# Four filler products ahead of the value projection, and a new order of small work in the first attention step

## The diff under test

Two filler products (128 columns of weights, 512 moving columns) go in front of `result(6)` and two behind `pick(7)`. In the first attention step the high parts of unit 0's probabilities are taken ahead of the rotation of head `nxt + 2` instead of behind it, the results of unit 0 ahead of the rotation of `nxt + 3`, and the splits of the weight chunks stand at other places between them; the number of splits is the same. VectorE's list is changed to match. Steps 1 to 7 are unchanged.

```diff
--- before.py
+++ after.py
@@ -60,6 +60,7 @@
 DVE_ROWS = tuple(k for k in range(NCHK) if k not in POOL_ROWS)
 EARLY_SPLITS = 2
 WARM = (12, 3, 3, 7, 1, 4, 5, 4)
+LATE_FILL = (2, 2)
 GAP = 5824 + 1024
 GRAIN, LINE, OFFSET = 32, 128, 64
 MAGIC = 12582912.0
@@ -855,11 +856,15 @@
             result(5)
             pick(3)
             pick(4)
+            pe.wait_ge(left_parts, LEFT_COUNT[-1])
+            fill(LATE_FILL[0], 1)
             result(6)
             result(7)
             pick(5)
             pick(6)
             pick(7)
+            pe.wait_ge(row_dve, len(DVE_ROWS))
+            fill(LATE_FILL[1], 0)
 
     return emit
 
@@ -1370,20 +1375,19 @@
                     rotate(nxt + 1)
                     split()
                     exps(1)
+                    probs_high(0)
                     rotate(nxt + 2)
-                    probs_high(0)
                     split()
-                    split()
+                    attn_high(0)
                     rotate(nxt + 3)
-                    attn_high(0)
-                    split()
                     split()
                     rotate(nxt + 4)
                     probs_high(1)
                     split()
+                    split()
                     attn_high(1)
-                    for _ in range(GQ - 3):
-                        split()
+                    split()
+                    split()
                     continue
 
                 split()
@@ -1615,23 +1619,22 @@
                     split()
                     roped(nxt + 1)
                     inverse(1)
+                    probs_low(0)
                     cosine_part(nxt + 2)
-                    probs_low(0)
-                    split()
                     roped(nxt + 2)
                     split()
+                    attn_low(0)
                     cosine_part(nxt + 3)
-                    attn_low(0)
+                    split()
                     roped(nxt + 3)
-                    split()
-                    split()
                     cosine_part(nxt + 4)
                     probs_low(1)
                     roped(nxt + 4)
                     split()
+                    split()
                     attn_low(1)
-                    for _ in range(GQ - 3):
-                        split()
+                    split()
+                    split()
                     continue
 
                 maxima(u)
```

## What the kernel has to compute

```python
h = s4d_kernel(log_dt, x, B, inv_A_real, A_imag, 1024)     # (16, 128, 1024), float32
h = h + attn(layernorm(h))                                 # 32 heads of 128, 8 key/value heads, causal
h = h + out + upd                                          # of layernorm(h)

# s4d_kernel: C from x, (16, 128, 64 states)
K = 2.0 * einsum('chn,hnl->chl', Cc, exp(dtA[:, :, None] * arange(1024))).real
# attn
q, k, v = h @ wq.T, h @ wk.T, h @ wv.T                     # then rotary on q and k
probs = softmax(q @ k.T / sqrt(128) + causal)
attn = (probs @ v) @ wo.T
# feed-forward with 16 experts of rank 16
out = h @ W.T + bias
upd = einsum('ebsr,eor,e->bso', einsum('bsd,erd->ebsr', h, A), Bf, coeffs * scales)
```

## Baseline

| | |
|---|---|
| time, median of 2 runs | 352.49 us (344.09 and 360.88) |
| the profiled execution's own time | 343.76 us |
| its span, slowest core (4) | 342.0 us, granted clock 0.995 |
| core 0 | 341.6 us, granted clock 0.989 |
| core 6 | 341.7 us, granted clock 0.995 |
| core 2, the fastest | 338.0 us, granted clock 1.000 |
| core 0, clock in 20 to 30 us and in 30 to 40 us | 0.85 and 0.81 |
| TensorE busy | 329.5 us (96%) |
| VectorE, ScalarE, GpSimd busy | 241.2 (71%), 211.2 (62%), 93.4 (27%) us |
| TensorE's share of the chain that ended last | 89% |

### Its profile

The page is one execution under the profiler, slowest core; times in us unless marked ns, Lnnn a source line. Parts: engine busy times, 40 slices in busy tenths (PEclk is TensorE's granted clock), DMA queues, the critical chain, the costliest instruction groups (busy, mean ns, idle before and its releaser), DMA issues.

```text
span 342.0 us, 6604 instructions; the slowest of 8 cores (338.0 to 342.0 us)
## 1 busy us (share of the span) xinstructions
PE 329.5 (96%) x2593; PEld 289.9 (85%) x2593; DVE 241.2 (71%) x385; ACT 211.2 (62%) x404; POOL 93.4 (27%) x111
## 2 busy tenths in 40 slices
PE   6999879999989999999999999999999999999996
PEld 6656658899987998899899899989989987778984
DVE  5869957587685589378568937937874867789913
ACT  4898584185893488188549718826864847668410
POOL 1879981022232141043024005202301312000000
PEclk9999989999999999999999999999999999999999
DMA  6980089977347235634733643672464353672303
GB/s 137 244 240 8 4 215 282 249 252 243 115 130 240 82 105 184 247 119 134 234 129 124 189 183 123 182 253 72 164 214 157 97 159 125 206 242 62 106 2 123
DMA packets 16863, 54.51 MB, mean 159 GB/s; under 512 B 2112, under 2 KB 3776, under 8 KB 16832
## 3 DMA queue, kind: packets, MB, share of 16 engines
q1 hardware_dynamic: 16016, 51.46, 48.6%
q0 software_dynamic: 816, 2.62, 2.5%
HBM read 50.93 MB, written 2.10 MB: 155 GB/s over the span
## 4 chain that ended last, share of the span: by engine, by line
PE 89%; ACT 4%; DVE 2%; issue 2%; DMA 1%; DVEq 0%; ACTq 0%
PE acc L1027 11%; PE acc L1025 11%; PE acc L1026 11%; PE proj L1025 10%; PE proj L1027 10%; PE proj L1026 10%; PE score L1150 4%; PE acc L1105 2%; PE acc L1109 2%; PE acc L1106 2%; PE pair L774 2%; PE turn L1159 2%; PE pair L808 2%; PE pair L801 2%; PE pair L815 1%
## 5 line engine op out<-in xcount | busy, mean ns | idle before, releaser
L1439 DVE TENSOR_TENSOR wl<-raw,wh 128x1024 fp32r<-128x1024 f32 x90 | 108.1, 1220 | 16.2 <-ACT wh L1253 15.8
L1253 ACT ACTIVATE wh<-raw 128x1024 fp32r<-128x1024 f32 x90 | 93.2, 1055 | 23.6 <-PE acc L1027 17.8
L1025 PE MATMUL proj<-xh,wh 128*128 128x256 f32 x336 | 95.8, 285 | 0.0
L1026 PE MATMUL proj<-xl,wh 128*128 128x256 f32 x336 | 93.5, 278 | 0.0
L1027 PE MATMUL proj<-xh,wl 128*128 128x256 f32 x336 | 93.5, 278 | 0.0
L1026 PEld LDWEIGHTS proj<-xl,wh 128*128 128x128 f32 x336 | 63.4, 189 | 0.4
L1025 PEld LDWEIGHTS proj<-xh,wh 128*128 128x128 f32 x336 | 63.2, 188 | 0.4
L1027 PEld LDWEIGHTS proj<-xh,wl 128*128 128x128 f32 x336 | 63.4, 189 | 0.0
L1320 ACT ACTIVATE prob<-prob,stat 128x128 f32<-128x128 f32 x64 | 25.0, 391 | 50.4 <-DVE stat L1543 50.4
L981 POOL TENSOR_TENSOR rot<-rot,sin_by 128x256 f32<-128x256 f32 x40 | 34.8, 871 | 59.7 <-ACT rot L1314 59.5
L1025 PE MATMUL acc<-wh,oh 128*128 128x512 f32 x128 | 51.0, 399 | 0.0
(11 more groups left out here) (224 smaller groups left out, 505.4 us busy)
## 6 DMA issues: line engine op xcount, KB each, us to landing
raw<-in_stream SPq DMA_DIRECT2D x92, 512.0 KB, 4.7
qsc<-qsc SPq DMA_DIRECT2D x4, 256.0 KB, 5.0
h_rows<-hx POOLq DMA_DIRECT2D x8, 128.0 KB, 4.9
h<-h_rows POOLq DMA_DIRECT2D x2, 512.0 KB, 12.2
out<-h SPq DMA_DIRECT2D x3, 256.0 KB, 2.1
bias<-in_bias POOLq DMA_DIRECT2D x1, 512.0 KB, 14.8
out<-h SPq DMA_DIRECT2D x2, 128.0 KB, 1.9
steps<-in_steps SPq DMA_DIRECT2D x1, 192.0 KB, 4.6
```

The source lines that it names most:

```text
L1025: mm(out, wah, bh, start=start, stop=False)
L1026: mm(out, wah, bl, start=False, stop=False)
L1253: nc.scalar.activation(dst, src, ACT.Copy).then_inc(done, 1)
L1439: v.tensor_tensor(dst, src, hi.bitcast(F32), ALU.subtract).then_inc(done, 1)
```

## Timing with the edit

The kernel now needs 1.0% less time.

The changed kernel took 340.64 us (median of 17 runs, 339.57 to 344.85), and the ratio to the kernel before is 0.9898 with a 95% interval of 0.9869 to 0.9928: 1.0% or about 3.5 us faster. The 16 runs of before had a median of 360.33 us because nine of them were disturbed executions of 360.27 to 361.14 us; all comparisons here leave such executions out, and the other seven took 342.76 to 346.10 us.

A forecast was written before the change was run, and what follows sets the result against it. TensorE, almost gapless behind 45 us, was the bound. Core 4: 342.0 - 1.5 + 0.2 - 0.9 = 339.8 us; core 0: 341.6 - 0.9 = 340.7 us sets the end, 1.3 us lower; from 343.76 to 342.5 us, range 340.5 to 346.5.

The forecast's parts named there:

- both mechanisms: Fillers keep core 4's clock mostly up from 46 to 50 us, 1.5 us; earlier high parts remove an attention wait, 0.9 us.
- the cap by core 0: Core 0 loses its clock between 20 and 40 us, gains nothing from fillers, and sets the end at 340.7 us.
- the prediction's own sum for core 4: Span of core 4, the slowest: 342.0 - 1.5 + 0.2 - 0.9 = 339.8 us.
- The clock term: Core 4, 46 to 50 us: 12 products at clock 0.57 instead of 19; seven at 0.21 us, 1.5 us lost.
- 0.2 us were set aside: Cost of the four fillers in idle time before result 7 and the first values product: 0.2 us at most.
- The attention term: First attention step: high parts ahead of the rotation start 0.8 us earlier, removing nearly all the 0.89 us wait; 0.9 us per core.

## Looking back

### Why the prediction was right or wrong

The time forecast, 342.5 us, was within 2% and the measured 340.64 us lies in the range, but the gain was more than twice the 1.3 us that were forecast: 1.0%, about 3.5 us. The direction and both mechanisms held. Two steps failed: the cap by core 0, which took 0.9 us off the forecast gain, and a term that was put at nothing, the long wait of TensorE inside the last of the products that hand the state-space results on.

**The main cause.** Two parts of about equal size. The fillers keep TensorE's clock at 2.4 GHz at the handover to the values: side by side on one chip the kernel before had a lowered mean clock on 29 of 96 cores in 12 executions and always on the slowest of them, the fillers alone on 3 of 80, the whole change on none of 32 (and on 6 of 144 in the first measurement). The time is that of the slowest of eight cores, and the fillers alone brought 0.35% (ratio 0.9965, 0.9930 to 0.9999). The new attention order shortens every core: from the start of the values to the end, cores with a full clock there took 295.5 us before and 294.3 us with that order alone, and alone it brought 0.39% (0.9961, 0.9939 to 0.9984). The whole change beside them had 0.9916.

**The cap by core 0 was wrong.** The prediction took the clock loss of core 0 between 20 and 40 us, seen in the one profiled execution, as standing, and let that core set the end at 340.7 us, so that the clock won on core 4 was worth next to nothing. In 12 other executions of before core 0 had a mean clock as low as 0.989 in none, and the slowest core was each time one at 0.994 or 0.995, another one from run to run. The trace shows what came with the loss. In front of the first result TensorE of core 0 idled for 2.31 us, and behind that its clock was 0.50 from 28 to 32 us:

```profile
28.00 1.93 PE L774 MATMUL pair<-waves,lt 128*32 128x64 f32 x64 [2.31 <-issue]
```

On the seven other cores this wait was 0.37 to 1.16 us and the clock stayed at 1.00 from 20 to 40 us. A trace of the fillers alone has one such core too, again core 0: a wait of 2.05 us there, the clock at 0.50 from 28 to 32 us, and a mean clock of 0.990. The loss is rare, but where it strikes it sets the time, as the cap says: a mean clock of 0.990 or less came in two of ten executions with the fillers alone (344.92 and 343.31 us) and in two of the 18 with the whole change whose cores are on record (344.85 and 343.37 us). Without the cap the prediction's own sum for core 4 was 339.8 us of span, 2.2 us less, against 338.7 us measured for the slowest core, 3.3 us less.

**A wait that the prediction left out.** Before, the last of the picks' products (those that hand the results on) came 1.15 to 1.43 us late on five of eight cores. With fillers in front of result 6 it came 0.80 us late or less on 55 of 56 cores, even where they had only 16 columns (the 56th is the core with the early loss, 1.46 us). On core 4 it is the largest term: the sum for it was 2.2 us less, 4.0 us were measured, and 1.7 us of them were won until the values start. In the time it is worth less. With this wait left as it was and the pair behind the last pick in place, two executions took 340.6 us on average (ratio 0.9926), beside 340.2 us of the whole change (0.9916) and 341.9 us with the attention order and no fillers. So the clock carries most of what the fillers bring, and the wait some 0.4 us that these few executions do not resolve.

**The clock term was sized right for one core, and its cause was right.** Seven products at 0.21 us gave 1.5 us; after the change that stretch has its 19 products at clock 1.00, and the two lowered cores of the profiled execution of before took 297.1 and 297.0 us from the start of the values to the end, where the others took 295.5 us on average. The granted clock fell from the upper of its two levels (2.4 GHz) towards 1.2 GHz after waits of TensorE of 0.5 to 0.7 us in front of result 7, 1.2 to 1.4 us inside the last pick and 0.5 us in front of the values. The Trainium skill, in "TensorE: Matmul & The Clock Gate", Part 1, "What's actually happening", says that the clock follows how busy the array has been recently; the traces agree, since filling one of these waits was enough: with the pair behind the last pick alone the 1.43 us wait stood, and the mean clock was 0.998 or more on all 16 cores of two executions. The same busy times gave both outcomes: in the kernel before, core 7 was busy for 2.22 us of 40 to 43 us and 1.94 us of 43 to 46 us and kept 1.00; with the attention order alone core 7 had the same 2.22 and 1.94 us and fell to 0.63 from 46 to 50 us.

**The fillers cost nothing that is seen.** 0.2 us were set aside. The pair in front of the values stands in time in which TensorE idled: from the last pick's late product to the values it was 0.74 us with the pair and without. The cost of the pair in front of result 6 was not measured by itself, as it comes with a shorter wait.

**The attention term was right in kind and in size.** 0.9 us were forecast from the 0.89 us wait. It went, as did 0.2 to 0.3 us in front of the second transposes, and 0.5 us came in on five cores of eight where a weight split that was moved back is late. From the values' start to the end cores with a full clock there got about 1.0 us shorter (295.5 to 294.3 with the order alone, 295.5 to 294.5 with the whole change).

### What to carry to other kernels

Before a gain is capped by another core, ask whether that core's loss is in every execution: where the time is that of the slowest of eight and a loss strikes a core in three, nearly every run pays for it, and removing it counts in nearly every run. Look also at what stands in front of such a loss: here it was one long wait of the same engine. Fillers in idle time right ahead of a long dense stretch cost little or nothing and were worth having here, where single waits were 0.5 to 1.4 us, and the test is the mean clock of all cores over many executions, not one trace. When small work is moved ahead of a rotation, look which weight split it pushes behind its product.

### What the runs showed of the hardware

**Breaks between blocks of instructions.** TensorE's timeline has breaks marked "issue", one 14 records before the end of a pair of picks, the next 125 product records later (14 + 32 + 32 + 47 before; 14 + 2 + 32 + 32 + 45 with the filler pair). Each product also has a weight load, so this is a fixed distance of about 250 instructions. Not every break fits: the one in front of result 7 (0.66 us) is marked "issue" too and lies between the two. In front of the long break one packet of the instruction queue starts. The DMA view of core 4 of before, from 41 to 42 us in 40 slices:

```profile
DMA  0000000000000000090000000000000000000000
GB/s 0 0 0 0 0 0 0 0 0 0 0 0 0 0 0 0 0 655 0 0 0 0 0 0 0 0 0 0 0 0 0 0 0 0 0 0 0 0 0 0
DMA packets 1, 0.02 MB, mean 16 GB/s; under 512 B 0, under 2 KB 0, under 8 KB 0
...
q8 instruction: 1, 0.02, 7.8%
```

It is 655 GB/s x 25 ns = 16 KB at 41.43 us, and the wait ended at 44.17, 2.7 us later. On cores 1, 5 and 7 of before packets at 39.85, 40.23 and 40.95 us were followed by ends at 42.43, 42.80 and 43.54: 2.6 us each time, and on core 6 one at 41.75 us by an end at 43.94, 2.2 us. On core 2 the packet started at 39.38 and there was no wait. The Trainium skill, in "Runtime: NRT & Kernel Launch", "Instruction fetch mechanics", says that each engine's sequencer fetches blocks of 256 instructions of 16 KiB through its own queue and that crossing a boundary is mostly hidden; the size and the distance agree, and here, with 64-column products at 1.6 us for 47, it was not hidden on five of eight cores. That the break is this fetch is argued from size, distance and times; no run took the fetch away. Why the packet starts late without instructions in front of result 6 (behind result 7 on those cores) and early with them stays open.

**One program, different chips.** The kernel before had medians of 354.74 and 361.61 us on two chips on which the kernels profiled beside it had a clock of 0.81 in 54 to 60 us, and took 341.89 to 344.78 us in the 12 executions on a third. On the first of these the intervals of the ratios were 0.4% to 0.6% to each side, as wide as the gain of either part.
